# Layer norm between two graph layers: logits two chunks later, sums and bias in PSUM, accumulators filled by ScalarE

### What does this kernel compute?

```python
def _layernorm(x, axis=-1, eps=1e-05):
    m = jnp.mean(x, axis=axis, keepdims=True)
    v = jnp.var(x, axis=axis, keepdims=True)
    return (x - m) / jnp.sqrt(v + eps)
...
    # layer 0
    msg_in = jnp.concatenate([x_i, x_j - x_i], axis=-1)
    h = jax.nn.leaky_relu(msg_in @ W1 + b1, NEG_SLOPE)
    h = jax.nn.leaky_relu(h @ W2 + b2, NEG_SLOPE)
    out = jax.ops.segment_sum(h, dst, num_segments=x.shape[0])
...
    # layer 1; loops are appended to src and dst
    x = (meta_x @ W).reshape(N, HEADS, DIM)
    a_src = jnp.sum(x * att_src, axis=-1)
    a_dst = jnp.sum(x * att_dst, axis=-1)
    logits = jax.nn.leaky_relu(a_src[src] + a_dst[dst], NEG_SLOPE)
    seg_max = jax.ops.segment_max(logits, dst, num_segments=N)
    ex = jnp.exp(logits - seg_max[dst])
    alpha = ex / (jax.ops.segment_sum(ex, dst, num_segments=N)[dst] + 1e-16)
    out = jax.ops.segment_sum(x[src] * alpha[:, :, None], dst, num_segments=N)
    return out.mean(axis=1) + bias
...
x = _layernorm(x + _L0_gnn_ref(x, ...), axis=-1)
x = _layernorm(x + _L1_gnn_ref(x, ...), axis=-1)
```

### Which lines change?

In the norm between the layers the logits of chunk c-2, no longer c-1, are taken in the pass for chunk c. The chunk sums and the variances lie in PSUM (`total`, `var` in `ps3`). The bias is copied to PSUM (`biasp` in `ps1`) and added from there, as VectorE's last operation of the stretch. ScalarE fills the four accumulators, after the last logits. Clearing `S` and `Y` moves between the last two logits. `total` and `var` are used by the final norm as well.

```diff
-        mean, var = mv[:, 0:NB], mv[:, NB:2 * NB]
+        mean = mv[:, 0:NB]
...
+        total, var = ps[3][:, P:P + NB], ps[3][:, 2 * P:2 * P + NB]
+        biasp = ps[1][:, P:P + D]
...
+        acc_ok = sem("acc_ok")
...
                 mm = mean[:, c * BC:(c + 1) * BC]
-                link(v.tensor_reduce(mm, y, AX.X, ALU.add))
+                tt = total[:, c * BC:(c + 1) * BC]
+                link(v.tensor_reduce(tt, y, AX.X, ALU.add))
                 if base == 0:
-                    v.tensor_scalar(mm, mm, 1.0 / D, None, ALU.mult).then_inc(meaned, 1)
+                    v.tensor_scalar(mm, tt, 1.0 / D, None, ALU.mult).then_inc(meaned, 1)
                     return
-                link(v.tensor_scalar(mm, mm, 1.0 / D, None, ALU.mult))
-                v.tensor_tensor(y, y, mm.unsqueeze(2).to_broadcast([P, BC, D]), ALU.subtract).then_inc(centred, 1)
+                link(v.tensor_scalar(tt, tt, 1.0 / D, None, ALU.mult))
+                v.tensor_tensor(y, y, tt.unsqueeze(2).to_broadcast([P, BC, D]), ALU.subtract).then_inc(centred, 1)
...
                 spreads(c, 0)
-                if c:
-                    logits(c - 1)
+                if c >= 2:
+                    logits(c - 2)
                 scale(chunk_of(x0, c), c, 0)
+            v.tensor_copy(biasp, biasb)
+            link(v.memset(S[:, :, :], 0.0))
+            logits(NCH - 2)
+            link(v.memset(Y[:, :, :], 0.0))
             logits(NCH - 1)
             dve.wait_ge(tab1["v"], NCH)
-            dve.wait_ge(x1_ok, NCH)
+            link(v.tensor_copy(iotas[1][:, :], iotas[0][:, :]))
...
-            for h in range(H):
-                link(v.tensor_copy(acc[:, :, h, :], x1[:, :, 0:D + 1]))
             dve.wait_ge(x_out, 16 * NCH)
             link(v.tensor_tensor(Mx[:, :, :], Mx[:, :, :], adst[:, :, :], ALU.add))
             link(v.scalar_tensor_tensor(Mx[:, :, :], Mx[:, :, :], 0.2, Mx[:, :, :], ALU.mult, ALU.max))
-            link(v.tensor_tensor(x1[:, :, 0:D], x1[:, :, 0:D], biasb.unsqueeze(1).to_broadcast([P, NB, D]), ALU.add))
-            link(v.memset(S[:, :, :], 0.0))
-            link(v.tensor_copy(iotas[1][:, :], iotas[0][:, :]))
...
-            link(v.memset(Y[:, :, :], 0.0))
...
             link(v.memset(ee[:, :, :], 1.0))
+            dve.wait_ge(acc_ok, H)
+            link(v.tensor_tensor(x1[:, :, 0:D], x1[:, :, 0:D], biasp.unsqueeze(1).to_broadcast([P, NB, D]), ALU.add))
             dve.sem_inc(sgv, 1)
...
+            act.wait_ge(tab1["m"], NCH)
+            for h in range(H):
+                a_.copy(acc[:, :, h, :], x1[:, :, 0:D + 1]).then_inc(acc_ok, 1)
```

### What does the profiler show before the change?

One profiled execution on the slowest core, in us unless ns is written; L12 is line 12 of the kernel. 1 busy time (PEld: TensorE's weight loads), 2 busy tenths in 40 slices (PEclk: granted clock), 3 DMA queues, 4 the chain that ended last, 5 costly groups with the idle time before them and its releaser, 6 DMA issues.

```text
span 8117.6 us, 248401 instructions
## 1 busy us (share of the span) xinstructions
PE 5900.3 (73%) x46756; PEld 4529.4 (56%) x46757; DVE 5636.7 (69%) x13486; ACT 3854.1 (47%) x10073; POOL 5839.0 (72%) x6169
## 2 busy tenths in 40 slices
PE   6778788778778777887546666666666666666667
PEld 5555566555555555565435555555555555555556
DVE  5555555555555555555658888888888888888887
ACT  4444444444444444444334545454454544545453
POOL 4777777777777777777577777777777777777760
PEclk8999999989999999999778889898898988988897
DMA  4222222222222222222211111112112111111110
GB/s 112 41 41 41 41 41 41 42 41 42 41 42 41 42 42 41 41 41 41 37 32 31 32 32 31 32 31 32 31 32 32 31 32 31 32 31 32 32 27 17
DMA packets 298880, 305.92 MB, mean 38 GB/s; under 512 B 192681, under 2 KB 196375, under 8 KB 297929
## 3 DMA queue, kind: packets, MB, share of 16 engines
q0 software_dynamic: 196896, 260.30, 18.0%
q1 hardware_dynamic: 99476, 38.71, 2.1%
q10 hardware_dynamic: 2068, 3.20, 0.1%
HBM read 285.45 MB, written 16.30 MB: 37 GB/s over the span
## 4 chain that ended last, share of the span: by engine, by line
POOL 40%; issue 24%; PE 16%; SPq 8%; DVE 4%; POOLq 3%; ACT 2%; DVEq 2%; DMA 1%; ACTq 0%
POOL big L508 40%; SPq L384 5%; PE pu L1113 3%; POOLq L496 2%; PE ps L995 2%; PE pu L1009 2%; ACT ST L1233 2%; SPq L380 2%; PE pu L1043 2%; PE ps L1032 2%; PE ps L1027 2%; SPq L382 1%; DMA big<-q_dram,idx 1%; PE pu L1039 1%; DVE state L842 1%
## 5 line engine op out<-in xcount | busy, mean ns | idle before, releaser
L508 POOL DMA_INDIRECT big<-q_dram,idx x3077 | 2905.9, 944 | 1030.8 <-issue 1024.7
L508 POOL DMA_INDIRECT big<-x_dram,idx x3076 | 2920.2, 949 | 970.4 <-issue 966.2
L1113 PE MATMUL pu<-Y,S 128*128 128x265 f32 x7856 | 2293.7, 440 | 1076.6 <-DVE state L842 1073.2
L1113 PEld LDWEIGHTS pu<-Y,S 128*128 128x128 f32 x7856 | 1587.3, 213 | 1436.3 <-issue 1156.4
L813 DVE TENSOR_TENSOR Y<-big,ps 128x1040 f32<-128x1040 f32 x982 | 1211.6, 1234 | 368.6 <-PE pu L1113 246.0
L612 DVE TENSOR_TENSOR S<-ps,few 128x1024 f32 x976 | 1195.3, 1225 | 158.0 <-DVE few L607 121.1
L652 DVE TENSOR_TENSOR ps<-ps,rowX 128x512 f32<-128x512 f32 x490 | 342.9, 700 | 1304.6 <-ACT rowX L1244 1300.6
L1233 ACT COPY ST<-ps 128x1024 bf16<-128x1024 bf16 x488 | 493.9, 1012 | 1257.9 <-PE ps L995 1242.5
L1009 PE MATMUL pu<-rowX,S 128*128 128x192 bf16 x3928 | 553.3, 267 | 429.0 <-SPq L406 383.3
L1316 ACT COPY ST<-ps 128x1024 bf16<-128x1024 bf16 x489 | 494.5, 1011 | 608.9 <-PE ps L1136 561.3
L1027 PE MATMUL ps<-big,identb 128*128 x2928 | 537.6, 294 | 244.4 <-ACT ST L1233 239.0
(11 more groups left out here) (180 smaller groups left out, 8261.7 us busy)
## 6 DMA issues: line engine op xcount, KB each, us to landing
big<-x_dram SPq DMA_DIRECT2D x6272, 0.3 KB
big<-q_dram SPq DMA_DIRECT2D x6144, 0.4 KB
big<-q_dram,idx POOLq DMA_INDIRECT x3077
big<-x_dram,idx POOLq DMA_INDIRECT x3076
rowX<-flag_dram SPq DMA_DIRECT2D x196, 32.0 KB
x_dram<-big SPq DMA_DIRECT2D x7, 483.0 KB, 6.7
idx<-srcT_dram SPq DMA_DIRECT2D x98, 32.0 KB
dstc<-dstT_dram SPq DMA_DIRECT2D x98, 32.0 KB
```

What stands on the lines that cost most here:

```text
L508: nc.gpsimd.indirect_dma_start(o, None, x_dram if l else q_dram, bass.IndirectOffsetOnAxis(ap=idx[:, half, t:t + 1], axis=0)).then_inc(gat ...
L1113: last = t_.matmul(bank, Sf[:, t, :], Y[:, t, :], start=(t == 0), stop=(t == 7))
```

### How fast was the old version?

| | |
|---|---|
| times of the kernel | 8108.80, 8119.82, 8120.24 us |
| the profiled execution: span, from first to last instruction | 8117.6 us |
| its own time | no time is on record for the profiled execution alone; the three above are the kernel's |
| ScalarE L1291, copy of a chunk, 128x896 | 0.95 us |
| GpSimd, second layer: first gather issued | 4025.28 us |
| busy: PE, VectorE, ScalarE, GpSimd | 73%, 69%, 47%, 72% |
| mean granted TensorE clock | 0.895 |
| granted clock, 3975 to 4032 us | 0.50 |
| chain that ended last: GpSimd, "issue", PE | 40%, 24%, 16% |
| one write to `x_dram` (L428), median to landing | 6.7 us; the last one 6.45 us |
| VectorE L813, one operand in PSUM, 128x1040 | 982 instructions, 1234 ns each |
| first VectorE instruction on gathered rows of layer 2 (L772) | 4116.42 us, after 68.37 us idle |

### What was expected?

Everything was taken to hang on the stretch from 3960 to 4116 us, behind which GpSimd issues gathers without a pause. 10 (norm) + 11 (gathers) - 1 (final norm) = 20 us off 8119.8 gave 8099 us, range 8089 to 8109.

### Did it help?

Change in run time: -0.22%.

The changed kernel takes 8093.05 us (median of 15 runs, 8087.50 to 8102.60), against 8111.20 us for the kernel before in as many runs beside it. The ratio is 0.9978, 95% interval 0.9971 to 0.9985: 18 us, 0.2%. The profiled execution took 8100.68 us, with a span of 8098.9 us (8117.6 before).

The account below looks back on a forecast made before the run.

Parts of the forecast that it names:

- The chunk period would fall from 6.7 to 5.05 us, worth 10 us: Norm between the layers: logits a chunk later let VectorE's scaling run beneath TensorE's products; 6 x 1.65 = 10 us over six chunks.
- The moved clearing of `S` and `Y` would fit under the last products: End of the norm between the layers: the moved fills of S and Y fit under the last products; no separate time given.
- GpSimd would no longer be held by VectorE, worth 11 us: Second layer's start: first and third gathers, 5.91 and 7.03 us, fall to about 0.94 us; 5.0 + 6.1 = 11 us.
- The writes overlap, so the last one would move by the same 10 us: Row writes behind the norm: each takes 6.5 us, but transfers overlap, so the last write moves by the same 10 us.
- strongest way to no gain: Seven writes drain serially at 6.5 us and the bias addition still holds GpSimd 6 us: some 5 us left, 8115 us.
- The fills would take ScalarE 26 us: After the norm: ScalarE's fills take about 26 us, bias 6.7 more, done near 4037, before first rows are needed near 4095.
- The final norm's sums in PSUM would cost at most 1 us: Final norm: keeping its sums in PSUM costs at most 1 us, subtracted from the gain.
- The second layer would shift by what its first gathers do: Second layer: GpSimd issues 3076 gathers without a pause, 949 ns each, so the layer shifts by whatever its first gathers do.

### Why the prediction held, and where its steps missed

The change was forecast at 8099 us, 20 us less, from two terms of 10 and 11 us less 1 us; measured were 8093 us and a gain of 18 us. The main cause is that GpSimd's gathers of the second layer start earlier and are no longer held up: the first gathered rows came at 4095.4 us instead of 4116.4, and 18.7 of those 21 us were left at the end of the profiled run. That the sum came so near is in part luck. Against the forecast the shorter norm gave 1.5 us more and the final norm's sums cost nothing where 1 us was set aside, while the last write took back 1.2 us, the second layer 2.2 and a later start of the norm 0.4. The forecast time was counted from 8119.8 us, the median of three runs, where fifteen gave 8111.2; so it came out 6 us too high although the gain fell 2 us short.

- *The chunk period would fall from 6.7 to 5.05 us, worth 10 us.* It fell to 4.84 us, and TensorE's last products came 11.5 us earlier after the norm's start. With the logits alone put back a chunk earlier the period was 6.74 us and the first rows came 10.6 us later than with the whole change. TensorE is what sets the period now: 1.74 us of transposes and 3.14 us of products follow each other, and the scaled chunk is ready 0.4 us before the products end.
- *The moved clearing of `S` and `Y` would fit under the last products.* It did: it lies between 3998.09 and 4002.87 us, and the products end at 4003.54.
- *GpSimd would no longer be held by VectorE, worth 11 us.* It was 11.1 us: gathers of 5.91 and 7.03 us became 0.95 and 0.94. With nothing but the bias operand back in SBUF one gather took 6.29 us while the addition kept its start and, within 0.03 us, its length (6.72 us against 6.69); so it is where the operand lies that counts, and moving the addition later was not enough. The copies of the accumulators are the weaker half of the evidence: when they were put back, GpSimd's first gather came too late to meet them. That they held it rests on the trace before, where a gather of 5.91 us ends at 4031.19 and the copies at 4031.07, and on two things that fit: in the six other profiles the first gather took 0.95 or 0.96 us, and in the changed kernel eight gathers ran beside ScalarE's copies at 0.94 to 0.95 us. The Trainium skill, "SBUF — State Buffer", section "Who interferes with whom", says that VectorE shares a pair of SBUF ports with GpSimd, that copies in VectorE's two-port modes take it for a whole instruction, and that an instruction with two SBUF inputs blocks a GpSimd instruction that reads SBUF; with the operand in PSUM it does not. The trace agrees for the addition, 6.29 us against 0.94. The same section infers that descriptor generation needs the pair's write interface, which a tensor-tensor operation does not take; here a gather, which also reads its indices (`idx`) from SBUF, was held by one, and no run separates the reading from the generating.
- *The writes overlap, so the last one would move by the same 10 us.* This step failed in part. The last write took 6.45 us to land before and 7.65 us in the profile of the change, and 11.6 to 12.9 us in the three variants that share the 4.84 us period (fills, bias and clearing put back; only the bias operand in SBUF; only the sums in SBUF). The forecast put a longer last write at nothing; it was 1.2 us, and 4 to 5 us more in those variants. Chunks that come faster put a write out before the last has landed, and in the three variants a packet then took 51 to 54 ns instead of 31. With the writes made to wait for each other, in one run, a packet took 31 ns again. The forecast's strongest way to no gain, writes draining one after the other, thus happened in part: it took back 4 to 5 us where it occurred, not 10. How often the changed kernel itself meets it is open: its one profile met it in passing (34 ns a packet), and why that one recovered was not tried.
- *The fills would take ScalarE 26 us.* They took 22.0 us. The estimate scaled the 0.95 us of an 896-element copy, which makes 27 us for four copies of 6370; one such copy took 5.50 us, which by these two rows is an estimated 0.83 ns an element and 0.2 us fixed. They end at 4025.6 us, and the bias at 4032.4, long before the first rows; so it cost nothing.
- *The final norm's sums in PSUM would cost at most 1 us.* From the first reduction of the final norm to the end it took 99.5 us before and after. In the norm between the layers they bring nothing: with the sums back in SBUF a short operation took 0.77 us instead of 0.18, and the period stayed at 4.84 us.
- *The second layer would shift by what its first gathers do.* From the first rows to the final norm's first reduction six of the seven profiles took 3900.5 to 3904.4 us, with first rows anywhere from 4095 to 4116 us (3893.5 in the variant with the writes apart, run on another chip). The 2.2 us that the changed kernel gave back there lie within that spread and were not traced further.

Both halves alone gave ratios of 0.9989 (logits a chunk earlier again) and 0.9988 (fills, bias and clearing back), each 0.9979 to 0.9998. Their gains, 0.11% and 0.12%, add up to the 0.22% of the whole, but the intervals are as wide as the gains; the stronger evidence is in the traces, where the first rows came 10.6 and 11.3 us later than with the whole change, 21.4 us of gain in all, and 5.3 of the 11.3 us are the slower last write.

### What carries over to other kernels?

When a loop waits for its own products before it prepares the next chunk, take the results one chunk later; then check what the faster chunks feed, because here the writes behind them began to overlap and in three of four profiles slowed each other. Before you move a long VectorE operation away from GpSimd's gathers, look whether one operand can lie in PSUM: that alone took the gather beside a 6.7 us addition from 6.29 to 0.94 us. Changes of 0.2% are settled by the starts of a few rows in the traces, with the end as a check.

### What did the runs show of the hardware that was not expected?

Writes of 276-byte rows (483 KB a chunk) from one queue moved at near 200 GB/s at their peak when alone. In three of the four kernels that issued the next one before the last had landed they moved at some 95 GB/s, with 51 to 54 ns a packet against 31; in the fourth, the changed kernel, it was 34 ns. A second thing hides in the end: on the chip of these profiles the final stage takes two lengths. These are the windows from the first to the last reduction of the final norm (busy us and count by engine, then granted clock, DMA share, GB/s), first in the changed kernel, then with the logits a chunk earlier:

```profile
7999.40:8088.40 89.00, 79.68 (x481) 77.39 (x480) 59.26 (x91) 29.91 (x53) 0.00 (x0) 0.69 0.13 32
```

```profile
8011.90:8086.60 74.70, 65.92 (x481) 63.44 (x480) 58.73 (x90) 30.05 (x53) 0.00 (x0) 0.83 0.16 38
```

The same 481 matmuls take TensorE 79.7 us at a mean granted clock of 0.69 and 65.9 us at 0.83, both means over the 1.2 and 2.4 GHz levels, and the stage is 14.3 us longer. It was 74.6 us with the fills put back, 89.1 us before, 89.0 and 89.8 us with the sums and with the bias in SBUF, and 86.0 us in the one run on another chip; and so the spans of the two half-changes, 8097.1 and 8096.3 us, look as good as the whole change's 8098.9, although their first rows came 12 us later; with the long stage both would have ended near 8111 us, an estimate (8097.1 + 14.3 and 8096.3 + 14.4). Between the layers the granted clock was 0.50, the 1.2 GHz level, through 34 us in which TensorE was busy for 32.84:

```profile
3970.00:4004.00 34.00, 32.84 (x147) 30.06 (x145) 25.42 (x49) 18.78 (x33) 6.75 (x4) 0.50 0.63 87
```

What raises or lowers it there was not tried.
